# Early-fusion transformer on eight cores: the units of all five engine programs in another order

**Profiler page.** How to read it: one execution, slowest core, us unless ns; L and a number is a source line. 1 busy time by engine, 2 the same in 40 slices (tenths; PEclk the granted TensorE clock), 3 DMA queues, 4 the chain that set the end, 5 groups by cost and what they waited for, 6 DMA issues and landing times.

```text
span 353.9 us, 8187 instructions; the slowest of 8 cores (350.1 to 353.9 us)
## 1 busy us (share of the span) xinstructions
PE 324.0 (92%) x2937; PEld 266.6 (75%) x2937; DVE 266.9 (75%) x936; ACT 211.8 (60%) x432; POOL 110.8 (31%) x199
## 2 busy tenths in 40 slices
PE   7899998989898999998989898988989998999994
PEld 7799885767676767766767576866677798998994
DVE  7833646786787778857787786778766798899993
ACT  1324534887797979877877758865724443444341
POOL 8211010332423133742541330684671505010000
PEclk9978999999999999999999999999999999999999
DMA  6992824354417121112111210000001204050400
GB/s 122 141 135 79 216 95 117 113 144 118 110 65 160 40 71 63 37 43 70 48 49 48 70 49 26 1 4 3 0 0 34 97 11 119 4 143 4 143 19 16
DMA packets 31404, 24.98 MB, mean 71 GB/s; under 512 B 6135, under 2 KB 30045, under 8 KB 30851
## 3 DMA queue, kind: packets, MB, share of 16 engines
q1 hardware_dynamic: 30891, 24.28, 27.4%
q10 hardware_dynamic: 472, 0.17, 0.3%
HBM read 14.01 MB, written 0.60 MB: 41 GB/s over the span
## 4 chain that ended last, share of the span: by engine, by line
PE 37%; issue 23%; POOL 14%; DVE 9%; DMA 7%; SPq 5%; ACT 4%; POOLq 0%; DVEq 0%
PE bank L1467 6%; PE bank L1476 6%; PE bank L355 6%; PE bank L1227 3%; DVE att_xm L677 3%; DMA tail_spread<-weights_dram 3%; SPq L534 3%; POOL att_rm L569 2%; DMA emb_img<-in_x_dram 2%; POOL h L584 2%; POOL att_rs L561 2%; PE bank L809 2%; DMA kst<-att_parts 2%; SPq L527 2%; PE bank L792 2%
## 5 line engine op out<-in xcount | busy, mean ns | idle before, releaser
L601 DVE TENSOR_REDUCE att_negm<-bank 99x2 f32<-99x394 f32 x128 | 68.3, 559 | 11.0 <-PE bank L792 10.4
L707 ACT ACTIVATE att_E<-bank 99x396 f32<-99x396 f32 (+1 forms) x128 | 58.7, 499 | 13.0 <-PE bank L780 10.2
L792 PE MATMUL bank<-kst,qst 112*99 112x396 f32 x128 | 48.0, 397 | 6.6 <-DMA kst<-att_parts 4.0
L780 PE MATMUL bank<-qst,kst 114*99 114x198 f32 (+1 forms) x256 | 47.1, 278 | 0.5 <-ACT att_E L707 0.2
L780 PEld LDWEIGHTS bank<-qst,kst 114*99 114x99 f32 (+1 forms) x256 | 35.7, 165 | 5.1 <-ACT att_E L707 1.9
L792 PEld LDWEIGHTS bank<-kst,qst 112*99 112x99 f32 x128 | 20.3, 164 | 17.9 <-DVE att_negm L601 7.7
L558 POOL TENSOR_TENSOR att_ve<-att_mv,eps 99x2 f32<-99x2 f32 x16 | 3.1, 196 | 86.7 <-DVE att_mv L615 86.7
L809 PE MATMUL bank<-att_E,vblk 98*32 98x198 f32 (+1 forms) x512 | 27.9, 335 | 0.2
L809 PE MATMUL bank<-att_E,oblk 98*32 98x198 f32 (+1 forms) x512 | 27.8, 334 | 0.0
L355 PE MATMUL bank<-emb_w,emb_img 112*98 112x128 f32 x128 | 23.9, 344 | 1.4 <-ACT emb_img L191 0.8
L355 PEld LDWEIGHTS bank<-emb_w,emb_img 112*98 112x98 f32 x128 | 22.8, 263 | 2.0 <-ACT emb_img L191 1.0
(11 more groups left out here) (220 smaller groups left out, 826.3 us busy)
## 6 DMA issues: line engine op xcount, KB each, us to landing
qst<-att_parts SPq DMA_DIRECT2D x48, 99.0 KB, 2.6
kst<-att_parts SPq DMA_DIRECT2D x96, 49.5 KB, 2.3
tail_spread<-weights_dram SPq DMA_DIRECT2D x4, 1096.0 KB, 7.5
emb_img<-in_x_dram SPq DMA_DIRECT2D x9, 196.0 KB, 9.0
tail_ew<-in_L_ffn_w_dram SPq DMA_DIRECT2D x1, 1024.0 KB
tail_ew<-in_L_ffn_w_dram SPq DMA_DIRECT2D x2, 512.0 KB
emb_img<-in_x_dram SPq DMA_DIRECT2D x6, 98.0 KB, 5.7
layers_w_qkv<-in_L_tok_qkv_w_dram SPq DMA_DIRECT2D x1, 576.0 KB
```

Source lines behind the costliest of these rows:

```text
L601: dve.tensor_reduce(negm[p][:, c_, g::PAIRS], src, AX.X, ALU.max, negate=True).then_inc(maxed, 1)
L707: act.activation(E[c_][0:nk, g, :, :], score_bank[u % 2][0:nk, 0:2 * NTP].rearrange("p (j t) -> p j t", j=2), ACT.Exp, scale=HD ** -0.5).t ...
L780: mm = pe.matmul(score_bank[u % 2][0:nk, j * NTP:(j + 1) * NTP], kst[q4][0:GUARD + 2, j, g, c_ * CP:c_ * CP + nk], qst[q4][0:GUARD + 2, g, :],
L792: pe.matmul(max_bank[u % 2][0:CP, 0:2 * NTP], qst[q4][0:GUARD, g, c_ * CP:(c_ + 1) * CP], kst[q4][0:GUARD, :, g, :], start=True, stop=True ...
```

**Timings so far.**

| what | value |
|---|---|
| measured, median of 3 runs | 358.4 us (356.34 to 359.47) |
| profiled execution, its own time | 355.71 us |
| its span (slowest core, core 0) | 353.9 us (cores: 350.1 to 353.9) |
| TensorE matmuls busy | 324.0 us, 92% of the span |
| VectorE, ScalarE, GpSimd busy | 266.9 us (75%), 211.8 us (60%), 110.8 us (31%) |
| mean granted TensorE clock, core 0 | 0.989 |

**Task.**

```python
def reference(x, x_txt, ...):            # x: 32 x 3 x 224 x 224, x_txt: 32 x 77, all float32
    h = _L0_tok_ref(x, ...)              # 16x16 patches @ conv_w, cls token, positions: 197 tokens x 128
        for i in range(4):               # DEPTH 4, 8 heads of 16, hidden 256
            y = layernorm(h, ln1_w[i], ln1_b[i])
            q, k, v = y @ qkv_w[i] + qkv_b[i]
            attn = softmax(q k^T * scale)
            h = h + (attn v) @ proj_w[i] + proj_b[i]
            y = gelu(layernorm(h, ln2_w[i], ln2_b[i]) @ fc1_w[i] + fc1_b[i])
            h = h + y @ fc2_w[i] + fc2_b[i]
        return layernorm(h, norm_w, norm_b)
    h = concatenate([h, _L0_txt_ref(x_txt, p)], axis=1)    # tree positions of 77 text tokens: 274 tokens
    h = h + _L0_attn_ref(_layernorm(h), ...)               # linear attention with l2-normed q, k; 512 wide MLP
    h = h + _L0_ffn_ref(_layernorm(h), ...)                # 8 experts of hidden 256, top 2 weighted
    return h
```

**Patch.** No unit is added, removed or altered in what it computes; no size, buffer or data type changes. The lists of units of all five engine programs get another order. Besides, `first_rstd` and `second_rstd` on GpSimd wait for their own engine's preceding result before they write their shared scratch tile, and a few of TensorE's bare waits are put in, left out or moved. The lines below are the core of a long diff: the start of each program and one layer item of each kind; the rest moves units by one to a few places in the same way.

```diff
     def first_rstd(i):
         p = i % 2
         pool.wait_ge(var, 2 * i + 2)
+        if i >= 1:
+            pool.wait_ge(rstd, i)
         C.pool_step(pool.tensor_tensor(ve[:, :], mv[p][:, :, 1], C.eps[0:CP, 0:2], ALU.add))
...
             def _(sp):
-                load_first_qkv(sp, C, A)
                 M.load_convolution(1)
                 sp.wait_ge(M.gap_zero, 1)
                 M.load_first_image(0)
                 M.load_convolution(0)
                 M.load_first_image(1)
                 M.load_image(1)
+                load_first_qkv(sp, C, A)
                 M.load_image(2)
-                load_row_biases(sp, C, A)
                 M.load_image(3)
                 L.stack_high(0)
                 L.stack_low(0)
+                load_row_biases(sp, C, A)
                 load_layer_weights(sp, C, A)
...
-                for u in range(0, 3):
+                for u in range(0, 4):
                     X.spread_shares(u)
-                X.store(0)
-                X.spread_shares(3)
-                for u in range(1, 4):
+                for u in range(0, 4):
                     X.store(u)
...
             def _(dve):
                 M.zero_gap(0)
-                M.zero_keys(0)
-                M.zero_gap(2)
                 M.walk_tokens()
                 M.position_and_cls()
+                M.zero_gap(2)
+                M.add_position(0)
+                M.copy_small()
+                M.zero_keys(0)
+                L.first_statistics(0)
+                M.tree_matrices()
+                L.first_norm(0)
                 M.first_turned_weights()
+                L.low_parts(0)
...
                 L.first_norm(7)
+                L.softmax_divided(4)
                 L.maximum(6, 0)
-                L.softmax_divided(4)
+                L.attention_residual(4)
                 L.maximum(6, 1)
-                L.attention_residual(4)
                 L.maximum(6, 2)
+                L.second_norm(4)
                 L.maximum(6, 3)
-                L.second_norm(4)
+                L.low_parts(7)
                 L.maximum(6, 4)
-                L.low_parts(7)
                 L.maximum(6, 5)
                 L.values_with_bias(6)
                 L.maximum(6, 6)
-                M.text_rows()
                 L.maximum(6, 7)
...
                 J.joint_norm(3)
+                J.key_products(2)
                 X.top_two(0)
-                J.key_products(2)
                 X.shares(0)
...
                 L.exponential(6, 0)
+                L.exponential(6, 1)
                 L.first_scaled(8)
-                L.exponential(6, 1)
                 L.exponential(6, 2)
+                L.exponential(6, 3)
                 L.high_parts(8)
-                for u in range(3, 7):
+                for u in range(4, 7):
                     L.exponential(6, u)
...
                 L.scores_for_max(6, 0)
-                L.scores_for_max(6, 1)
                 L.scores(5, 0)
                 L.scores(5, 1)
                 L.turn_first(7)
+                L.project_out(4)
+                L.scores_for_max(6, 1)
+                L.scores(5, 2)
+                L.scores(5, 3)
+                L.project_in(7)
                 L.scores_for_max(6, 2)
-                L.project_out(4)
-                L.scores(5, 2)
-                L.project_in(7)
-                L.scores(5, 3)
+                L.scores(5, 4)
+                L.scores(5, 5)
                 L.scores_for_max(6, 3)
-                L.scores(5, 4)
+                L.scores(5, 6)
+                L.scores(5, 7)
                 L.scores_for_max(6, 4)
-                L.scores(5, 5)
-                L.scores_for_max(6, 5)
-                L.scores(5, 6)
                 L.turn_second(4)
                 L.project_values(6)
-                L.scores(5, 7)
-                L.scores_for_max(6, 6)
+                L.scores_for_max(6, 5)
                 pe.wait_ge(L.lo, 16)
                 L.mlp_up(4)
+                L.scores_for_max(6, 6)
                 L.scores_for_max(6, 7)
                 L.values(5, 0, 0)
                 L.mlp_down(4)
```

More of the change, by code:

```diff
@@ new lines, in _ @@
+                M.zero_keys(0)
+                L.first_statistics(0)
+                M.tree_matrices()
+                L.first_norm(0)
+                M.first_turned_weights()
+                L.low_parts(0)
+                M.copy_known(0)
+                M.add_position(1)
+                M.zero_keys(1)
+                L.first_statistics(1)
+                M.copy_known(1)
+                M.powers_of_p()
+                L.first_norm(1)
+                L.maximum(0, 0)
+                M.add_position(2)
@@ L1764, in _ @@
+                L.maximum(0, 1)
+                M.copy_known(2)
+                for u in range(2, 5):
+                    L.maximum(0, u)
+                M.copy_known(3)
+                L.maximum(0, 5)
+                L.maximum(0, 6)
+                M.zero_keys(2)
+                L.first_statistics(2)
                 L.values_with_bias(0)
-                L.maximum(0, 6)
+                L.maximum(0, 7)
+                L.first_norm(2)
                 M.copy_known(4)
-                L.maximum(0, 7)
@@ L1768, in _ @@
-                L.first_statistics(2)
-                L.first_norm(2)
+                L.low_parts(1)
                 M.copy_known(5)
-                L.low_parts(1)
                 M.add_position(3)
+                L.low_parts(2)
+                L.first_statistics(3)
+                for u in range(0, 6):
+                    L.maximum(1, u)
                 L.values_with_bias(1)
-                L.first_statistics(3)
-                L.low_parts(2)
+                L.maximum(1, 6)
+                L.maximum(1, 7)
@@ L1784, in _ @@
                 L.second_norm(0)
+                L.maximum(2, 3)
+                L.maximum(2, 4)
                 L.low_parts(3)
-                L.maximum(2, 3)
+                L.maximum(2, 5)
                 L.values_with_bias(2)
-                for u in range(4, 8):
-                    L.maximum(2, u)
+                L.maximum(2, 6)
+                L.maximum(2, 7)
                 L.values_with_bias(3)
@@ L1800, in _ @@
                 L.second_norm(1)
-                L.maximum(3, 4)
                 L.low_parts(4)
-                for u in range(5, 8):
+                for u in range(4, 8):
                     L.maximum(3, u)
@@ L1807, in _ @@
                 L.first_norm(5)
+                L.softmax_divided(2)
                 L.maximum(4, 0)
-                L.softmax_divided(2)
+                L.attention_residual(2)
                 L.maximum(4, 1)
-                L.attention_residual(2)
+                L.second_norm(2)
                 L.maximum(4, 2)
+                L.low_parts(5)
                 L.maximum(4, 3)
-                L.second_norm(2)
-                L.low_parts(5)
                 L.maximum(4, 4)
-                L.maximum(4, 5)
                 L.values_with_bias(4)
-                L.maximum(4, 6)
-                L.maximum(4, 7)
+                for u in range(5, 8):
+                    L.maximum(4, u)
                 L.mlp_residual(2)
@@ L1829, in _ @@
                 L.second_norm(3)
+                L.maximum(5, 3)
                 L.low_parts(6)
-                L.maximum(5, 3)
                 L.maximum(5, 4)
@@ L1855, in _ @@
                 L.first_norm(8)
+                L.softmax_divided(5)
                 L.maximum(7, 0)
-                L.softmax_divided(5)
+                L.attention_residual(5)
                 L.maximum(7, 1)
-                L.attention_residual(5)
                 L.maximum(7, 2)
+                L.second_norm(5)
                 L.maximum(7, 3)
-                L.second_norm(5)
-                L.maximum(7, 4)
                 L.low_parts(8)
-                L.maximum(7, 5)
-                L.maximum(7, 6)
                 L.values_with_bias(7)
-                L.maximum(7, 7)
+                for u in range(4, 8):
+                    L.maximum(7, u)
                 L.mlp_residual(5)
@@ L1878, in _ @@
                 L.low_parts(9)
-                for u in range(3, 7):
+                L.maximum(8, 3)
+                L.values_with_bias(8)
+                for u in range(4, 8):
                     L.maximum(8, u)
-                L.values_with_bias(8)
-                L.maximum(8, 7)
                 L.mlp_residual(6)
@@ L1894, in _ @@
                 L.maximum(9, 6)
+                L.maximum(9, 7)
                 L.values_with_bias(9)
-                L.maximum(9, 7)
                 L.low_parts(10)
@@ L1906, in _ @@
                 L.second_norm(8)
+                L.low_parts(11)
                 L.maximum(10, 3)
-                L.low_parts(11)
+                L.maximum(10, 4)
                 L.values_with_bias(10)
-                for u in range(4, 8):
+                for u in range(5, 8):
                     L.maximum(10, u)
@@ L1956, in _ @@
                 L.first_norm(15)
```

(112 more changed lines are left out.)

616 lines of the change are left out of this document (302 added, 314 removed).

**Outcome.** New time over old: 1.049, so slower.

| | before | after |
|---|---|---|
| measured, median | 358.1 us | 375.9 us (374.5 to 377.0) |
| ratio of the times | | 1.049, 95% interval 1.043 to 1.056: slower |
| spans of the cores | 350.1 to 353.9 us, median 352.2 | 363.6 to 373.2 us, median 367.1 |
| mean granted TensorE clock of the cores | 0.982 to 0.994 | 0.942 to 0.974 |
| half-clock time of a core, median | 8.8 us | 29.4 us |

What follows compares the result with a forecast made beforehand. TensorE was taken to set the pace, so only its waits and start could be won: 358.4 - 2.8 (layers) - 1.2 (start) + 0.8 (joint and expert stages), given as 355.6 us, 8 times in 10 between 350.5 and 360.5.

Steps and rivals of the forecast that it cites:

- TensorE sets the pace, and only its waits can be won or lost: Whole kernel: no matmul is removed, so only TensorE's waits, 6.4 and 6.1 us per 80 us, and its start can change.
- The waits in the layers shrink from 11.1 us by a quarter: Layers: TensorE's waits for stacks (4.0 us), second norm (2.8), maxima (2.3) and divided softmax (2.0) shrink, winning 2.8 us.
- The weights' load out of the head of the queue gives 1.2 us at the start: Start: first query-key-value weights, 0.197 MB or 1.5 us at 133 GB/s, no longer precede the first image; 1.2 us won.
- The GpSimd waits cost next to nothing: GpSimd: the added waits are on results of its own queue, so they cost next to nothing.
- The joint and expert stages go both ways, 0.8 us lost: Joint and expert stages: moves go both ways, one delaying the first top-two selection; 0.8 us lost.
- The delayed top-two selection: Expert stage: the first top-two selection comes later, behind key products; named for the 0.8 us taken back.
- The strongest way to slower is image 2's gap, cleared behind the token walk: Start: VectorE may clear image 2's gap only after about 14 us, loads slip 4 us; with new layer waits, 362 us.

**Why the prediction was wrong.**

The main cause: the new order makes TensorE wait longer at single places, and behind many of these waits its granted clock falls to half, so that the same matmuls take longer. The longest single wait of a core is 1.8 to 2.5 us (on one core 3.8 us), where the old order had none over 1.31 us on any core behind the first 3 us. Counted over the eight cores, TensorE has no wait over 1.4 us in the old order and 36 in the new one, and behind 23 of the 36 the clock fell within 2.5 us; the median half-clock time of a core went from 8.8 to 29.4 us. In the mean of the cores the span grew by 15.8 us (352.0 to 367.8 us): TensorE stands still for 7.7 us more (24.0 to 31.7 us) and is busy for 8.1 us more (324.0 to 332.1 us) with the same 2937 matmuls, while it has 21 us more at half clock.

That the waits let the clock fall was tried. With matmuls that nobody reads in front of nine of the waits, and all units in the changed order, the kernel took 367.5 instead of 375.9 us and the half-clock time of a core fell from 29.4 to 10.1 us, though these matmuls are work on top and bring no input sooner. So about half of the 17.8 us is the clock. The length of a single wait doesn't settle whether it falls, however: behind 13 of the 36 waits it didn't, one of them 2.03 us long.

Point by point:

- "TensorE sets the pace, and only its waits can be won or lost": right as to the engine, wrong as to the sum. The prediction priced TensorE's work as fixed. The same 2937 matmuls kept it busy for 334.5 us instead of 324.0 on the slowest cores; in the mean of the cores it was 332.1 us instead of 324.0, and 324.6 with the nine fillers in place, so the difference is the clock's. The clock's term was missing altogether.
- "The waits in the layers shrink from 11.1 us by a quarter": the step that failed. (The prediction speaks of giving back a quarter, 2.8 us; its sum counts the 2.8 us as what is won.) The moves of one place on VectorE were read as gains, but the same units had moved on TensorE as well. On core 0 the wait for the divided softmax fell from 2.0 to 0.9 us and that of the score matmuls for the maxima from 2.3 to 2.0; that for the stacks' DMAs rose from 4.0 to 6.0 us and that for the second norm from 2.8 to 5.7 us, and a new one of 2.5 us stands ahead of the turning of the maxima. The four came to 14.6 us instead of 11.1. An order of five lists can't be judged from one of them.
- "The weights' load out of the head of the queue gives 1.2 us at the start": right in sign and about right in size for the images. The first image's matmuls began at 10.9 us instead of 11.7 and the second's at 18.8 instead of 20.1, and the first scores for maxima at 33.9 instead of 37.0 us (medians); how much of this is the load and how much the other moves at the start was not tried. It was given back by item 2: the row biases, now issued behind the first stack, landed 10.4 us after their issue on core 0 and held up the maxima (TensorE waited for 1.9 us), and the store of the maxima took 5.3 us there, beside the layer weights. With the biases' load alone put back TensorE no longer waited for that store on any core, but for the stack of item 1 instead, 1.5 to 2.3 us, and the clock still fell. The stretch up to item 2 took 25.3 us, against 26.5 in the changed kernel and 22.1 before. So this load is a part of the loss in the first items; what the rest is was not tried.
- "The GpSimd waits cost next to nothing": not tried by themselves. The kernel with only the layer items in the new order has them too and lost 4 to 5 us in all, so they can't be more than a part of that.
- "The joint and expert stages go both ways, 0.8 us lost": ten times too small. With the old order put back behind the layers the kernel took 367.6 us, so these stages cost 8.3 us (7.4 us by the median length of this part in the traces, 114.2 to 106.8 us). Most of it is one collision: GpSimd's inverse root for the first expert norm now came right ahead of two additions of 99x384, where two more units had stood between, so that the additions ran beside the norm on VectorE. The norm took 2.34 instead of 0.84 us, TensorE waited 1.80 instead of 0.30 us, and then worked at half clock for 10 to 14 us on seven of eight cores. With three GpSimd units put back, the norm took 0.84 us, the wait was 0.30 us, the clock stayed at 1.00 behind it on core 0, this part of the kernel became 5.9 us shorter and the kernel took 368.0 us, 7.9 us less. With six filler matmuls in this wait and the norm as slow as it was, this part became 4.7 us shorter and the kernel took 371.2 us: so 4.7 us were the clock, and the other 1.2 us of the 5.9 are close to the 1.5 us by which the wait had grown. The delayed top-two selection, which the prediction named, was still in place when the three GpSimd units were put back: it can have cost no more than the 1.5 us that this part then still took over the old order's.
- "The strongest way to slower is image 2's gap, cleared behind the token walk": it was cleared late (the loads began at 12.5 us on core 0), but not as late as feared, as the token walk had begun at 2.5 us, and image 2's matmuls began sooner than before (28.5 instead of 31.1 us). The price of that way, 362 us, was too low, since no way to slower counted the clock.
- The sum itself has a slip: 358.4 - 2.8 - 1.2 + 0.8 is 355.2 us, not 355.6. It changes nothing in the outcome, 375.9 us.

The Trainium skill, page "SBUF — State Buffer", section "Who interferes with whom", says that VectorE's `tensor_scalar` can take the port pair that it shares with GpSimd, that the pair goes to one of them for a whole instruction, and that the other blocks. The runs agree: 2.34 us beside GpSimd's additions, 0.84 us without them, and the two slow instructions of the three, 1.02 and 1.15 us long, each ended within 0.1 us of the end of an addition.

Where the 17.8 us came from, by parts put back: 8.3 us from the joint and expert stages (375.9 to 367.6 us). With the start put back too, so that only the layer items have the new order, the kernel took 361.0 us, 1.015 times the kernel before (1.002 to 1.027): 4 to 5 us are the items themselves, most of it in items 11 to 14, which took 38.8 instead of 35.2 us in the median without any half clock. That leaves some 5 us for the start and the first items. The last two are differences between sessions and good to a few us. Behind the same wait of 1.83 us for a second norm near 200 us the clock fell on five of eight cores with the new start and on two of eight with the old one. In four other kernels with the new start and the same items it was three to six of eight, so this difference may be chance; what decides on a core stays open.

**What to carry to other kernels.**

On an engine that is busy for over 90% of the time, ask of a new order how long the longest single wait is, not only what the waits sum to: a norm that came 1.5 us late, with a wait of 1.8 us for it, cost 5.9 us here. Where such a wait can't be taken away, matmuls that nobody reads, in a bank that the engine is next to write, can win back the clock's part: 8.4 us at nine waits here. And when GpSimd units are moved, look at what VectorE does at that time, above all its norms and copies between tiles of SBUF.

**What the runs showed of the hardware.**

- A wait of 1.8 us could be enough for the granted clock to fall to half (2.4 to 1.2 GHz), for longer on some cores than on others in the same execution: behind the 1.80 us wait near 270 us on seven of eight cores for 10 to 14 us and on one for 3.4 us, although TensorE was busy for 11.68 of the 11.70 us behind it on core 0; behind the 1.83 us wait near 200 us with the old start on two of eight only.
- There was no length of a single wait that told a fall from none. In the kernel before, waits of 1.25 to 1.31 us had no fall behind them; in the changed one a core fell behind a wait of 1.23 us (at 86 us), one behind 0.77 us (at 180 us) and one behind 0.65 us (at 286 us), and one didn't behind 2.03 us (at 47 us). Every core of the kernel before also fell at 18 to 22 us for 3.4 to 10.2 us, on core 1 with no wait over 0.5 us from 3 us on.
- A us at half clock cost a third to a half of a us. In the joint and expert stages cores of the changed kernel with one load put back took 111.0 us with 3.4 us at half clock and 115.0 with 15.5 (0.33), and the changed kernel took 114.2 us with 13.0 us and, with the filler ahead of the expert norm's turning, 109.5 us with 2.8 (0.46); over the whole kernel 8.1 us of busy time for 21 us (0.38).
- Three VectorE instructions of 99x128 that take 0.84 us together without GpSimd took 2.34 us on all eight cores while two GpSimd additions of 99x384, 1 us each, ran.
